# An adaLN transformer block on eight cores: order of the early weight loads, place of the gate row's products, and additions from PSUM

**Profile.** The page is one execution under the profiler, slowest core; times in us unless marked ns, Lnnn a source line. Parts: engine busy times, 40 slices in busy tenths (PEclk is TensorE's granted clock), DMA queues, the critical chain, the costliest instruction groups (busy, mean ns, idle before and its releaser), DMA issues.

```text
span 320.7 us, 4227 instructions; the slowest of 8 cores (318.0 to 320.7 us)
## 1 busy us (share of the span) xinstructions
PE 309.2 (96%) x1468; PEld 259.1 (81%) x1468; DVE 207.6 (65%) x360; ACT 177.4 (55%) x338; POOL 150.4 (47%) x130
## 2 busy tenths in 40 slices
PE   7999779999999999999999999999999999999994
PEld 7988557888888888888888888888877899888883
DVE  2756688676783887479793847556686969332425
ACT  3374374678574656666676666756692436343210
POOL 1460654999855666563956756571910110000004
PEclk9999997999999999999999999999999999999998
DMA  7999412264747418633361541400130007700003
GB/s 188 313 297 288 135 47 80 71 180 145 228 139 246 173 33 259 234 93 137 98 198 38 191 133 40 159 0 2 57 139 3 0 0 222 271 1 2 0 1 135
DMA packets 12695, 39.90 MB, mean 124 GB/s; under 512 B 1792, under 2 KB 2048, under 8 KB 12160
## 3 DMA queue, kind: packets, MB, share of 16 engines
q1 hardware_dynamic: 12240, 39.21, 38.1%
q10 hardware_dynamic: 432, 0.40, 0.4%
HBM read 38.55 MB, written 1.05 MB: 123 GB/s over the span
## 4 chain that ended last, share of the span: by engine, by line
PE 80%; DMA 6%; DVE 5%; issue 3%; ACT 2%; POOL 2%; SPq 1%; DVEq 0%
PE bank L927 76%; DMA wqkv_raw<-wqkv 4%; DMA w_int<-wmod_cols 3%; PE bank L1000 2%; DVE prob_sum L699 2%; DVE silu L732 1%; POOL w_hl L362 1%; ACT bank L484 1%; PE bank L943 1%; PE bank L1060 1%; ACT prob L484 1%; SPq L290 1%; DVE res L912 0%; PE bank L1028 0%; DVE hF L908 0%
## 5 line engine op out<-in xcount | busy, mean ns | idle before, releaser
L927 PE MATMUL bank<-hT_hl,w_hl 128*128 128x512 f32 (+1 forms) x676 | 155.3, 385 | 3.6 <-DVE q_hl L705 2.3
L927 PEld LDWEIGHTS bank<-hT_hl,w_hl 128*128 128x128 f32 x676 | 124.5, 190 | 29.1 <-issue 2.7
L362 POOL TENSOR_TENSOR w_hl<-wqkv_raw,w_hl 128x512 fp32r<-128x512 f32 x48 | 62.1, 1309 | 45.7 <-ACT w_hl L455 43.1
L927 PE MATMUL bank<-wo_hl,v_hl 128*128 128x512 f32 x208 | 50.0, 390 | 0.0
L683 DVE TENSOR_REDUCE neg_max<-bank 128x1 f32<-128x512 f32 x64 | 43.3, 690 | 8.4 <-PE bank L927 8.4
L927 PE MATMUL bank<-k_hl,q_hl 128*128 128x512 f32 x192 | 46.2, 390 | 1.0 <-DVE k_hl L710 1.0
L484 ACT ACTIVATE bank<-bank,neg_max 128x512 f32<-128x512 f32 x60 | 39.6, 660 | 13.1 <-DVE neg_max L683 13.1
L927 PEld LDWEIGHTS bank<-wo_hl,v_hl 128*128 128x128 f32 x208 | 38.9, 188 | 8.1
L927 PEld LDWEIGHTS bank<-k_hl,q_hl 128*128 128x128 f32 x192 | 36.0, 188 | 8.9 <-issue 1.4
L699 DVE SCALAR_TENSOR_TENSOR prob_sum<-bank,inv_sum,prob_sum 128x512 f32<-128x512 f32 x45 | 33.7, 748 | 1.1
L388 POOL TENSOR_TENSOR v_hl<-v_sum,v_hl 128x512 fp32r<-128x512 f32 x15 | 19.5, 1297 | 26.2 <-ACT v_hl L503 26.1
(11 more groups left out here) (128 smaller groups left out, 368.6 us busy)
## 6 DMA issues: line engine op xcount, KB each, us to landing
w_int<-wffn SPq DMA_DIRECT2D x15, 768.0 KB, 6.1
wqkv_raw<-wqkv SPq DMA_DIRECT2D x15, 512.0 KB, 4.1
wqkv_raw<-wqkv SPq DMA_DIRECT2D x18, 256.0 KB, 3.1
wo_raw<-wo SPq DMA_DIRECT2D x16, 256.0 KB, 3.6
hF<-wmod_rows SPq DMA_DIRECT2D x3, 1024.0 KB, 7.6
wqkv_raw<-wffn SPq DMA_DIRECT2D x3, 768.0 KB, 5.4
w_int<-wmod_cols SPq DMA_DIRECT2D x4, 512.0 KB, 9.1
res<-x SPq DMA_DIRECT2D x4, 256.0 KB, 4.2
```

Source lines behind the costliest of these rows:

```text
L362: return pool.tensor_tensor(w_hl[:, h % 2, LO, cols], wqkv_raw[:, h % 2, a, :, :].rearrange("p k n -> p (k n)"), as_f32(w_hl[:, h % 2, HI, ...
L927: ins = pe.matmul(out_, lhsT_hl(left), rhs_hl(right), start=start and n == 0, stop=stop and n == len(passes) - 1)
```

**Starting point.**

| | before |
|---|---|
| time, median of 3 (lowest to highest) | 322.74 us (321.74 to 323.06) |
| time of the profiled execution, span of its slowest core | 322.49 us, 320.7 us |
| spans of the 8 cores | 318.0 to 320.7 us |
| busy: TensorE, weight loads, VectorE, ScalarE, GpSimd | 96%, 81%, 65%, 55%, 47% |
| granted TensorE clock of the slowest core, 48 to 54 us | 0.72 of full |
| the same core, 80 to 312 us | 1.00 of full |
| DMA, mean over the span | 124 GB/s |
| DMA, mean over the first 60 us; in most slices until 33 us | 188 GB/s; 250 to 360 GB/s |
| last addition on VectorE (256 columns) | 0.72 us, from 316.99 us |

**Reference program.**

```python
mod = (_silu(L0_c) @ L0_wmod).reshape(L0_c.shape[0], 6, 1, -1)
sa, ca, ga, sb, cb, gb = (mod[:, 0], ..., mod[:, 5])
ga = (2 * (ga >= 0) - 1) * jnp.maximum(jnp.abs(ga), 0.25)      # gb likewise
h = _layernorm(x, axis=-1) * (1 + ca) + sa
x = x + ga * _L0_attn_ref(h, L0_attn_w_qkv, L0_attn_w_o)       # 16 heads of 128, softmax(q k^T / sqrt(128)) v, then w_o
h = _layernorm(x, axis=-1) * (1 + cb) + sb
x = x + gb * _L0_ffn_ref(h, ...)                               # silu(gate) * up, then down; hidden size 1408, int weights
return x
```

**Change tried.** Weights of heads 1 to 3 are loaded ahead of the first rows of wo, the row of the second shift and the three scales; the gate's row is loaded ahead of head 1's weights. The products of the gate's row move from the end of unit 0 to just before the first query split on VectorE, with their running sum in PSUM, and their high half on ScalarE from unit 0 to the head; TensorE's sum of that row moves from unit 1 to unit 0. ScalarE's split of head 1's q and k weights moves behind the splits of head 0's query and key. TensorE does three blocks of head 0's v in the head instead of two and one block of head 1's q. At the end piece 1 is added on VectorE instead of GpSimd, and VectorE's own pieces are gated in place in PSUM.

```diff
--- before.py
+++ after.py
@@ -55,13 +55,13 @@
 
 
 PIECES = [(t, slice(0, D)) for t in range(ST - 1)] + [(ST - 1, slice(0, D // 2)), (ST - 1, slice(D // 2, D))]
-POOL_ADDS, DVE_ADDS = (0, 1, 3), (2, 4)
+POOL_ADDS, DVE_ADDS = (0, 3), (1, 2, 4)
 SP_STORES, ACT_STORES = (0, 2, 4), (1, 3)
 
 
 WO_IN_UNIT = {2: [0, 1], 3: [2, 3], **{u: [u] for u in range(4, LAST - 1)}, LAST - 1: [LAST - 1, LAST]}
 
-PART_UNIT = {ROW_GA: 0, ROW_SB: 4, ROW_CB: 6, ROW_GB: 8}
+PART_UNIT = {ROW_GA: -1, ROW_SB: 4, ROW_CB: 6, ROW_GB: 8}
 PART_OF = {u: r for r, u in PART_UNIT.items()}
 PROJECTED = LAST - 1 - GROUP
 FIRST_CHECK = 4
@@ -294,18 +294,18 @@
                     load_w0(0)
             load_w0(1)
             load_w0(2)
+            load_row(ROW_GA)
             load_wqk(1)
-            load_row(ROW_GA)
             load_wv(1)
+            load_wqk(2)
+            load_wv(2)
+            load_wqk(3)
+            for h in range(WO_RAW):
+                load_wo(h)
+            load_row(ROW_SB)
             sp.dma_start(sg_col[:, :], scale_gate).then_inc(d_scale, 16)
             sp.dma_start(su_col[:, :], scale_up).then_inc(d_scale, 16)
             sp.dma_start(sd_row[:, :], scale_down.partition_broadcast(P)).then_inc(d_scale, 16)
-            for h in range(WO_RAW):
-                load_wo(h)
-            load_wqk(2)
-            load_wv(2)
-            load_wqk(3)
-            load_row(ROW_SB)
             for u in range(HEADS):
                 if u + 4 < HEADS:
                     load_wqk(u + 4)
@@ -564,9 +564,10 @@
                 act.wait_ge(s_hF, k + 1)
                 act.activation(hT_hl[:, HI, k, :], ps[k][:, :], ACT.Copy).then_inc(s_hhi, 1)
             w0_hi(2)
-            wqk_hi(1)
             q_hi(0)
             k_hi(0)
+            wqk_hi(1)
+            part_hi(0)
             wv_hi(1)
             for u in range(HEADS):
                 if 0 < u and u + 2 < HEADS:
@@ -726,10 +727,12 @@
                 dve.wait_ge(d_row[r], 16)
                 if r:
                     dve.wait_ge(s_row, r)
-                dve.tensor_scalar(part, row_in[r][:, 0, :], cS[:, 0:1], None, ALU.mult).then_inc(s_part, 1)
+                total = part if r else ps[BANK_SUM][:, :]
+                dve.tensor_scalar(total, row_in[r][:, 0, :], cS[:, 0:1], None, ALU.mult).then_inc(s_part, 1)
                 for j in range(1, KT):
                     dve.wait_ge(s_part, KT * r + j)
-                    dve.scalar_tensor_tensor(part, row_in[r][:, j, :], cS[:, j:j + 1], part, ALU.mult, ALU.add).then_inc(s_part, 1)
+                    dve.scalar_tensor_tensor(total if j < KT - 1 else part, row_in[r][:, j, :], cS[:, j:j + 1], total,
+                                             ALU.mult, ALU.add).then_inc(s_part, 1)
 
             def part_lo(n):
                 dve.wait_ge(s_parthi, n + 1)
@@ -801,6 +804,7 @@
             mod1_cols(3)
             for k in range(1, KT):
                 h_lo_first(k)
+            row_part(ROW_GA)
             q_lo(0)
             k_lo(0)
             for u in range(HEADS):
@@ -905,15 +909,17 @@
 
             def gated(n, t, cols):
                 dve.wait_ge(s_total, t + 1)
-                dve.tensor_tensor(down[:, t, cols], ps[t][:, cols], gates[:, GATE_B, cols], ALU.mult).then_inc(s_gated, 1)
+                into = down[:, t, cols] if n in POOL_ADDS else ps[t][:, cols]
+                dve.tensor_tensor(into, ps[t][:, cols], gates[:, GATE_B, cols], ALU.mult).then_inc(s_gated, 1)
 
             def add(n, t, cols):
                 dve.wait_ge(s_gated, n + 1)
-                dve.tensor_tensor(res[:, t, cols], res[:, t, cols], down[:, t, cols], ALU.add).then_inc(s_fin_dve, 1)
-
-            for n in range(3):
+                dve.tensor_tensor(res[:, t, cols], ps[t][:, cols], res[:, t, cols], ALU.add).then_inc(s_fin_dve, 1)
+
+            gated(0, *PIECES[0])
+            for n in (1, 2):
                 gated(n, *PIECES[n])
-            add(2, *PIECES[2])
+                add(n, *PIECES[n])
             gated(3, *PIECES[3])
             gated(4, *PIECES[4])
             add(4, *PIECES[4])
@@ -1016,7 +1022,8 @@
                 project_out(BANK_E, t, heads, True, True).then_inc(s_e, 1)
 
             def modulation_row(u, r):
-                pe.wait_ge(s_vsum, u)
+                if u:
+                    pe.wait_ge(s_vsum, u)
                 if r in (ROW_GA, ROW_GB):
 
                     pe.wait_ge(s_partlo, (ROW_GA, ROW_GB).index(r) + 1)
@@ -1171,16 +1178,15 @@
             project_k(0, [3])
             pe.wait_ge(s_ones, 1)
 
-            project_v(0, range(KT // 2))
-            project_q(1, [0])
+            project_v(0, range(KT - 1))
             for u in range(LAST):
                 scores(u)
                 if u:
                     query_sums(u - 1)
-                project_q(u + 1, range(KT) if u > 1 else range(1, KT))
+                project_q(u + 1, range(1, KT) if u == 1 else range(KT))
                 project_k(u + 1)
                 if u == 0:
-                    project_v(0, range(KT // 2, KT))
+                    project_v(0, [KT - 1])
                     project_q(2, [0])
                 if u - 1 in PART_OF:
                     modulation_row(u, PART_OF[u - 1])
```

**After the run.** The edit saved 1.2% of the run time.

The changed kernel took 318.36 us (median of 4, 318.13 to 318.79) beside 322.36 us for the kernel before (median of 4, 321.74 to 323.06). The ratio is 0.9879, with a 95% interval of 0.985 to 0.9908: 1.2% faster, 4.0 us. The range held it; the forecast gain of 5.0 us was one microsecond too large.

A forecast was written before the change was run, and what follows sets the result against it. In the first 60 us TensorE was taken as never short of work, stopping only where split operands come late. 6.3 + 0.3 - 1.6 = 5.0 us of gain, so 317.7 us, range 315.8 to 320.6 us.

The forecast's parts named there:

- 1.7 us for the slow stretch: Behind TensorE's last stop, twelve products took 4.57 us against 2.88 us; this should go with the stops, another 1.7 us.
- 2.3 us for the stop: TensorE's wait for a query's low half, blamed on VectorE's gate row products in unit 0 delaying unit 1's maxima and splits.
- why head 2's weights were late: Their load, queued behind wo rows and scales, held ScalarE 3.4 us until 33.0 us; the change moves it ahead of 1.3 MB.
- the base of the sum: Ceiling of 6.3 us in the first units: 4.6 us of TensorE's stops and 1.7 us of slow stretch.
- The charge of 1.6 us: Cost for later first query and key splits, the gate's finish before unit 1's maxima, and head 1's later weights: 1.6 us.
- their 0.3 us: At the end, the final addition of 0.72 us beside GpSimd may shrink by about 0.3 us, with one operand in PSUM.
- The slower side: Gate row lands 3 to 4 us late, TensorE stops about 5 us before the first query split: about 324.5 us; slower 0.04.

**Why the prediction was right, and where it was off.**

In what follows unit 0 and unit 1 are the stretches that work on heads 0 and 1, and the middle stretch runs from TensorE's first scores to its last matmul's end.

**The main cause.** The kernel gained 4.0 us (322.36 to 318.36 us) above all because VectorE's four products of the gate row left unit 0, where they stood before the maxima of unit 1. With those products alone put back the kernel took 3.0 us more (ratios to the kernel before of 0.9973 against 0.9879; 2.8 us by the medians against a kernel timed beside it that differs from the whole change in the last additions only), and TensorE stopped 1.9 to 2.0 us for a query on every core, as against 0.4 us. Of the 3.0 us the stop itself is 1.4 us, read from the cores that had it alone, and the stretch at a lower clock that it can set off is 1.6 us more. The prediction named this stop and its cause. It took 1.7 us for the slow stretch, from twelve products of 4.57 us against 2.88 us, and that was well sized; its 2.3 us for the stop were too much by 0.9 us. The other 0.9 us of the gain (ratio 0.9973 against 1) go with a second stop, in unit 0, which is gone too; how it divides among the parts of the change is not settled. With the old load order put back beside the products the time was that of the kernel before (ratio 1.0007), although the trace, of the fastest of those executions, had no stop in unit 0 on six of eight cores.

**The clock.** In the kernel before the granted clock fell to a mean of 0.72 from 48 to 54 us on the slowest core, and in the kernel with the products put back to 0.72 from 44 to 50 us on one core, while another core with the same stop of 1.96 us kept 1.00. Microsecond by microsecond TensorE ran at full clock (1.00, 2.4 GHz) before the stop, at half (0.50, 1.2 GHz) for about 3 us behind it, and at full clock again. The Trainium skill, in "TensorE: Matmul & The Clock Gate", Part 1, gives these two levels, an idle and a busy one, and says that activity releases the lower one. These rows agree, and add that the same stop set it off on five cores of eight. Not every stretch is at one of the two levels: with the late loads held back, on another chip, cores 4 to 7 stood at 0.81 from 30 to 38 us. As the time is that of the slowest of eight cores, such a stop is nearly always paid with its slow stretch: the clock's mean was 0.991 or less on at least one core in nine of ten executions with the products put back, and the tenth, at 319.39 us, was the fastest.

**A step that failed: why head 2's weights were late.** The prediction said that they were queued behind 1.3 MB of wo and scales (it is 1.0 MB), and that loading them first would remove the stop in unit 0. As the cause of that stop this was wrong, or at the most a part of it. With the old load order put back into the changed kernel, ScalarE waited 1.6 us for them again as mean of the cores, but TensorE had no stop over 0.5 us in unit 0, and the time rose by about 1.1 us (ratio 0.9916 against 0.9879, intervals overlapping). In the kernel before, what made the weights late was what was issued behind them: 1.5 MB, head 3's weights and another row, from 24.2 to 25.2 us on. Held back to after 27 us by one wait, with the 1.0 MB still ahead, they let ScalarE's wait fall from 2.6 to 0.3 us as mean of the cores, and the kernel before became 1.3 us faster (ratio 0.9959, 0.9938 to 0.9981). The change gets the same effect from a part of it that the prediction passed over: ScalarE splits head 1's weights after head 0's query and key, GpSimd's low parts follow later, and SyncE's loads into that buffer wait for them. With this order of splits, and the order of TensorE's products that goes with it, put alone into the kernel before, head 3's weights were issued at 27.3 us or later, and ScalarE's wait fell to 0.7 us, though the time (ratio 0.998, 0.9954 to 1.0006) was not clear of the kernel before. Whether the load order would have removed the stop by itself is not shown: no run put it alone into the kernel before.

**A term that was mis-sized: the base of the sum.** The prediction took 6.3 us of stops and slow stretch from one core, the slowest of one execution. That core did lose 5.9 us of its middle stretch (290.83 to 284.96 us); the mean of the cores lost 4.2 us (289.18 to 284.94 us), since the others had 2.3 to 3.6 us of waits there and not 4.6 us. On three of them (cores 2, 3 and 5) the slow stretch stood behind the stop in unit 0, at a granted clock of 0.72 to 0.78 from 38 to 44 us, and the stop in unit 1 was then only 0.7 to 0.9 us: two stops in a row do not simply add. The time of before is also a maximum over cores that are slow for different reasons. In the profiled pair the missing part is in the head: the slowest core after began its scores at 27.28 us, 2.1 us later than that of before. This is no cost of the change. On both cores the scores begin 8.9 us after the start of the last long matmuls for the modulation's columns, whose loads come first in both kernels, and with the same head and only the last additions put back they began at 24.98 to 26.38 us, 25.5 us as mean, against 25.4 us before.

**The charge of 1.6 us against the change was too high.** It had three parts. The delay of the first query and key splits cost nothing measurable: the products took 3.1 us and the key's split was done 0.2 us before TensorE needed it. Head 1's weights, 1 MB later in the queue, still landed before their split. Of the 2 us of the gate's finish before the maxima of unit 1, TensorE felt 0.44 us at the most.

**The last additions brought nothing of their 0.3 us.** The addition shrank from 0.72 to 0.42 us, but with the old additions put back the kernel took 317.84 us (ratio 0.9892 against 0.9879). The store behind it, which sets the end, took 2.9 us to land as mean of the cores in the changed kernel and 2.4 us with the old additions; why is not shown.

**How much of it was luck.** Base, charge and last additions were all too large, by 2.1, by 1.2 to 1.6 and by 0.3 us. The first and the last raised the forecast gain and the charge lowered it, so that the sum came within 1.0 us of the measured gain partly because its errors cancelled.

**The slower side.** The prediction's way to a slower time was a gate row that lands too late. It did not: on the slowest core its products began at 22.73 us directly behind the split before them, with no wait for the load.

**What to carry to other kernels.**

Where engines work in order and one is nearly saturated, look for short jobs that a helper does between its tasks for it, and move them to where the helper idles: 3.9 us of VectorE's work in the wrong place cost 1.4 us as a stop and 1.6 us more as a slow stretch of TensorE. If a load lands late, read what is issued behind it and when, not only what is ahead; holding back what is not needed yet can be enough without moving the urgent load up. Sum a gain from all cores' traces and not from the slowest core of one execution, which is also the unluckiest: that core showed 5.9 us here, the mean of the cores 4.2 us, and the timed runs 4.0 us.

**What the runs showed of the hardware.**

- Loads issued later delayed an earlier one. With 1.5 MB issued from 24.2 to 25.2 us on, head 2's weights, themselves issued at 17.9 to 18.8 us, were split at 30.5 to 33.3 us; with the 1.5 MB held back to 27.4 us or later, at 30.1 to 31.6 us. The Trainium skill, in "DMA: Bandwidth & Descriptors", section "Queues, rings and completion order", says that each DMA engine consumes descriptors in ring order, while completion over the engines is not in the order of issue. This case's traces do not show the order inside a ring. Where the delay arises is open; that it is the memory, shared with a neighbouring core that loads at the same time, is a guess that no run here tests. The same page, section "Bandwidth", says that two cores of one HBM domain get roughly half of its bandwidth each, about 358 GB/s; the 250 to 360 GB/s that a core moved in most slices until 33 us fit that.
- VectorE's f32 work on two SBUF operands was slower beside GpSimd. The last addition of 256 columns took 0.72 us beside a GpSimd addition of 0.72 us, and 0.42 us with one operand in PSUM beside the same GpSimd addition. The gate row's three later products, which read two operands from SBUF, took 3.24 us in the kernel before, where GpSimd added from 37.86 to 39.35 us beside them, and 2.33 us with the products alone put back, where GpSimd was idle. The Trainium skill, in "GPSIMD Engine Reference", section "8. Key points", says that GpSimd shares its SBUF interfaces with VectorE, and that instructions with two SBUF inputs contend; the addition and the three products agree. The row's first product reads a single tensor from SBUF, and yet it took 1.53 us beside a GpSimd addition and 0.74 us in the head with its result in PSUM; its cause is not shown.
- TensorE felt only a part of ScalarE's wait for weights: with 0.81 us of it one core of the kernel before had no stop in unit 0, with 1.63 us one had 0.8 us, and with 3.88 us one had 2.8 us; in the changed kernel with the old load order, 1.4 to 1.6 us of it left four cores without a stop in unit 0, and 2.2 us cost 0.5 us.
